# Gathers of a slot wait for the gathers of the slot ahead, in a graph network on one core

**Trace summary.** The page is one execution under the profiler, slowest core; times in us unless marked ns, Lnnn a source line. Parts: engine busy times, 40 slices in busy tenths (PEclk is TensorE's granted clock), DMA queues, the critical chain, the costliest instruction groups (busy, mean ns, idle before and its releaser), DMA issues. The chain is left out here.

```text
span 5948.4 us, 91837 instructions
## 1 busy us (share of the span) xinstructions
PE 3828.1 (64%) x24220; PEld 3323.9 (56%) x24220; DVE 3263.8 (55%) x10239; ACT 2442.6 (41%) x8504; POOL 2510.8 (42%) x2591
## 2 busy tenths in 40 slices
PE   2266666665516666666562577777777399986687
PEld 2255554554415555545451466666666399986487
DVE  5266556565706556666562366666666533342697
ACT  0265555564307555555440555555543300000255
POOL 5446665566162566556625265655663200000000
PEclk9977778787756767777775577777767599996555
DMA  3233334443122333444312233333332400000001
GB/s 63 54 80 84 83 91 100 98 101 85 42 53 70 81 85 86 100 99 101 92 44 54 60 82 83 82 81 81 82 78 50 151 2 2 2 12 12 0 3 21
DMA packets 596224, 391.01 MB, mean 66 GB/s; under 512 B 441289, under 2 KB 518209, under 8 KB 595719
## 3 DMA queue, kind: packets, MB, share of 16 engines
q1 hardware_dynamic: 392839, 156.17, 10.5%
q0 software_dynamic: 81344, 86.38, 8.9%
q10 hardware_dynamic: 121536, 142.57, 8.1%
HBM read 317.05 MB, written 67.75 MB: 65 GB/s over the span
## 5 line engine op out<-in xcount | busy, mean ns | idle before, releaser
L613 POOL DMA_INDIRECT arena<-node_table,arena x2490 | 2407.5, 967 | 1849.4 <-issue 625.6
L767 PE MATMUL ps<-arena 128*128 128x129 f32 x4980 | 1074.2, 353 | 339.1 <-DVE arena L915 124.7
L767 PEld LDWEIGHTS ps<-arena 128*128 128x128 f32 x4980 | 906.4, 255 | 441.7 <-DVE arena L915 150.4
L912 DVE TENSOR_SCALAR arena<-arena 128x128 f32<-128x128 uint16 x2490 | 883.3, 359 | 427.3 <-DMA arena<-in_attr 148.5
L883 DVE TENSOR_TENSOR arena<-ps,arena 128x258 f32<-128x258 f32 x1245 | 523.7, 421 | 892.6 <-PE ps L756 333.4
L676 ACT ACTIVATE arena<-arena 128x129 f32<-128x129 f32 x2490 | 743.1, 301 | 597.7 <-issue 332.1
L756 PE MATMUL ps<-arena 128*128 x2496 | 552.0, 359 | 182.3 <-issue 141.9
L793 PE MATMUL ps<-stage,al 128*128 128x400 bf16 x1190 | 400.4, 428 | 368.4 <-issue 223.9
L756 PE MATMUL ps<-arena,e 128*128 x2484 | 563.3, 366 | 100.0 <-issue 54.9
L1160 PE MATMUL ps<-arena 128*128 128x192 bf16 x6875 | 587.6, 247 | 56.8 <-PEq L86 40.6
L1160 PEld LDWEIGHTS ps<-arena 128*128 128x128 bf16 x6875 | 585.5, 98 | 59.0 <-issue 58.1
(11 more groups left out here) (322 smaller groups left out, 4500.8 us busy)
## 6 DMA issues: line engine op xcount, KB each, us to landing
arena<-in_attr SPq DMA_DIRECT2D x1245, 96.0 KB
arena<-slot_rows ACTq DMA_DIRECT2D x249, 320.0 KB
arena<-node_table,arena POOLq DMA_INDIRECT x2490
edge_counts<-al ACTq DMA_DIRECT2D x397, 100.0 KB
edge_counts<-stage ACTq DMA_DIRECT2D x198, 100.0 KB
arena<-edge_counts SPq DMA_DIRECT2D x24, 500.0 KB
stage<-edge_counts SPq DMA_DIRECT2D x16, 500.0 KB
residual<-arena SPq DMA_DIRECT2D x3, 800.0 KB
```

What stands on the lines that cost most here:

```text
L613: pool.indirect_dma_start(out=RING[:, t % R_SLOTS, XO:RW], out_offset=None, in_=xt_t[:, :], in_offset=bass.IndirectOffsetOnAxis(ap=IDX[:, ...
L767: ins = pe.matmul(BPS[j % 2][:, 0:AB], WOH[j % 2][:, q], RING[:, r + q, D32:D32 + AB], start=q == 0, stop=q == BT - 1)
L912: ins = dve.tensor_scalar(WOH[j % 2][:, q], iota1[:, 0:P], DZT[:, t:t + 1], PT[w % 2][:, c:c + 1], ALU.is_equal, ALU.mult)
```

**Starting point.**

- time, median of 3 runs: 5954.19 us (5941.06 to 5956.33)
- profiled execution: 5950.15 us, span 5948.4 us
- TensorE matmul busy: 3828.1 us (64%)
- VectorE busy: 3263.8 us (55%)
- GpSimd busy: 2510.8 us (42%)
- ScalarE busy: 2442.6 us (41%)
- DMA, mean: 66 GB/s

**Reference program.**

```python
def _transformer_conv(x, src, dst, edge_attr, Wq, bq, Wk, bk, Wv, bv, We, Ws, bs):
    q = x @ Wq + bq
    k = x @ Wk + bk
    v = x @ Wv + bv
    e = edge_attr @ We
    kj = k[src] + e
    alpha = jnp.sum(q[dst] * kj, axis=-1) / jnp.sqrt(jnp.float32(D))
    amax = jax.ops.segment_max(alpha, dst, num_segments=N)
    p = jnp.exp(alpha - amax[dst])
    denom = jax.ops.segment_sum(p, dst, num_segments=N)
    w = p / denom[dst]
    msg = (v[src] + e) * w[:, None]
    agg = jax.ops.segment_sum(msg, dst, num_segments=N)
    return agg + x @ Ws + bs
```

**Modification.** Before GpSimd issues the two gathers of a slot, it now also waits on the semaphore of the slot ahead, until both of that slot's gathers have landed (each counts 16 on it). The count is computed by a small function, which VectorE's `product` now uses too; what `product` waits for is the same. Nothing else is changed.

```diff
+                def landed(j):
+
+                    return 16 * BT * (l * len(range(j % LEAD, NBAT, LEAD)) + j // LEAD + 1)
+
                 def slot_free(eng, j):
 
                     if j >= RBAT:
@@ -609,6 +613,8 @@
                     st = Steps(pool, s["pst"])
                     for j in range(NBAT):
                         slot_free(pool, j)
+                        if j:
+                            pool.wait_ge(got[(j - 1) % LEAD], landed(j - 1))
                         for t in range(BT * j, BT * j + BT):
                             pool.indirect_dma_start(
                                 out=RING[:, t % R_SLOTS, XO:RW], out_offset=None, in_=xt_t[:, :],
@@ -874,7 +880,7 @@
 
                     def product(j):
 
-                        dve.wait_ge(got[j % LEAD], 16 * BT * (l * len(range(j % LEAD, NBAT, LEAD)) + j // LEAD + 1))
+                        dve.wait_ge(got[j % LEAD], landed(j))
                         dve.wait_ge(eld[j % LEAD], 16 * (j // LEAD + 1))
```

**Estimate beforehand.** The prediction took the gathers to set the pace at 3.85 us a slot: 212 us more a layer, less 55 us at its end, leaves 156 us, 468 us for three layers, so 6420 us, range 6040 to 6950.

**Effect.** The kernel now needs 23.8% more time.

The kernel became slower: 7364.9 us (7358.45 to 7381.3), against 5955.3 us before in the same comparison, a ratio of 1.2375 (95% interval 1.236 to 1.239), 1410 us more. The prediction had been 6420 us with a range to 6950. Of the runs behind the times in this text one stands apart: the kernel of the third experiment took 6555.4 us in one of its nine, at a granted clock of 1.0, where the others took 5819.5 to 5893.3 us, and the ratio given for it leaves that one out.

The account below looks back on a forecast made before the run.

Parts of the forecast that it names:

- The mechanism: In each layer's gather cycle: landing no longer hidden by the ring, gathers set the pace, 1598 us a layer, 212 more.
- the size of the landing: Between one slot's gathers and the next: landing and wake-up 1.65 us on 2.2 us of descriptors, 3.85 us a slot.
- The saving at the end of a layer: From last gather to end of aggregation: 40 us in place of 96 with the ring empty, 55 us saved a layer.
- The rival that was to make it faster: At the layer's start, spaced gathers free standing engines; landing 1.0 us, 3.2 a slot, about 5610 us; chance faster 0.13.

Follow-up runs that it names:

- the third experiment: Against the changed kernel, GpSimd waits only for the first gather of the slot ahead, on its own semaphore; 5851.6 us, ratio 0.9898 to the kernel before.

**Why the prediction was wrong.**

The measured outcome: 7364.9 us in place of 5955.3, slower by 1410. Its main cause is that the landing of a slot's two gathers, with GpSimd's restart after it, now stands in the loop that issues them: 2.46 us of idle GpSimd between one slot's gathers and the next, on top of 2.2 us for the descriptors. A slot takes 4.68 us (the first layer's gathers go from 98.1 to 2039.6 us, 415 slots), where the kernel before took 3.34, and nothing else in the layer is slower than that: 45 such slots make up the 213 us between two of its softmaxes. Four runs that change only which landing is waited for show it. Waiting for the slot two places ahead hides the landing behind one slot's descriptors: 5913.4 us, as before the change (5909.6 in the comparison of these runs). Waiting for only the first gather of the slot ahead takes 1.25 us off the wait: 3.41 us a slot and 5851.6 us. Waiting for every single gather makes it 6.17 us a slot and 9272.9 us. Keeping the wait for the first 55 slots of a layer only gives 5894.1 us.

- **The mechanism was right.** The prediction said that the ring hides the landing before the change, that the change puts it into the cycle of each slot, and that the gathers then set the pace all through. The page after shows it: VectorE's product waits 3023.0 us for gathers, and GpSimd 2665.0 us.

- **The step that failed is the size of the landing, with the wake-up after it.** The sum put it at 1.65 us (a slot 3.85 us): 1.37 us from the one place where the trace before shows an engine standing ready for a gather, VectorE's start after the end of the gather's record, and 0.28 us for other traffic, for which it had no row. It measured 2.46 us. VectorE was the wrong engine to read. In the changed kernel it starts 1.58 us after the record's end (912.70 after 911.12), close to that row, but GpSimd, which waits for the same landing, starts its next gather only 0.71 to 0.73 us after VectorE (913.43, 917.91). About every fifth slot waits longer (3.24 us ahead of 908.90, 3.27 ahead of 1907.80): the slots in which a 320 KB load of index rows is issued wait 3.20 us on average, the others 2.26, and this brings the mean to 2.46. That the load is what holds their gathers up was not tried apart. The error of 0.83 us a slot, 1245 times, is 1033 us.

- **The Trainium skill had a nearer size, though not for quite the same stretch.** The Trainium skill, "DMA: Bandwidth & Descriptors", section "Anatomy of one DMA — SWDGE (gpsimd) path", puts the fixed cost of a transfer from GpSimd, setup and completion together, at about 2.0 us, most of it the time until the last write is confirmed. An estimate worked out from that section is 2.2 + 2.0 = 4.2 us a slot. That this is nearer to 4.68 us is in part luck. GpSimd stood idle 2.16 us behind each gather where every gather waited for the one ahead, and 2.46 us behind a pair in the changed kernel, but both are longer than the landing: in the changed kernel VectorE starts some 0.7 us earlier on the same one, and where every gather waited, the landing came 2.5 us (median) after the start of a gather's record, some 1.6 us after the record's end.

- **The saving at the end of a layer was put too small, and this hid a little of the error.** With the ring run empty, 55 us a layer were to come back behind the last gather; 71, 79 and 93 us came back. The gathers of the three layers took 1644 us longer, and less 243 us for these tails that leaves 1401 us of the 1408 between the profiles.

- **The rival that was to make it faster came half true.** It held that the engines stand still while the ring is filled in a burst, 36 to 41 us at a time, and that spaced gathers would free them. They did: the first product starts at 129.3 us in place of 244.7. But its other half, a landing of 1.0 us, was off by more than a factor of two (2.46 us), and at 4.68 us a slot the first window's softmax comes only 37 us sooner (293.1 in place of 330.4), and from there each window of 45 slots takes about 213 us in place of about 145.

- **TensorE's lower clock is a consequence.** Its granted clock in the windows of the first layer fell from 0.77 to 0.56 of 2.4 GHz, while it waited with the other engines, and matmuls took longer (833 us in place of 611 for about as many). But with the wait two places ahead it was 0.76 again at the old time, and with the wait for every gather the time rose by another 1908 us, where a clock falling on to 1.2 GHz could have stretched TensorE's 1163 us a layer by some 190 (an estimate from the two clocks), 570 in the three.

**What to carry to other kernels.**

A wait for a transfer by the engine that issues the next one adds the whole landing, and its own restart, to each turn of its loop (2.46 us a slot here); what counts is not how many waits there are but whether one more piece of issuing lies between the transfer and the wait for it (here one slot, 2.5 us of descriptors, hid it all). To size such a wait, read it from the engine that will wait, or add its own restart: a row of another engine gives only the landing. And an engine with a ring of slots in hand is not free: before, the gathers had 2.5 us to do against 3.3 us a slot, so there was some 0.8 us to give away, and the wait took 2.46.

**What the runs showed that I had not expected.**

GpSimd restarts 0.7 us later than VectorE on the same landing, in each of the cycles shown.

While gathers are issued back to back (records of 0.94 us with gaps of 0.30), waits of the other engines end late, and at a fixed step: VectorE's copies came at 150.00, 192.00 and 234.05 us in the kernel before, and at 139.19, 181.19 and 223.19 with the wait two places ahead, 42.0 us apart in both, up to the end of the burst. With the wait kept for the first 55 slots only, it came later, when the following slots were gathered in a burst: ScalarE stood idle for 25.4 us up to 369.12 us. In the kernels where GpSimd paused between the slots of the first fill, the same copies were 5.44 us apart, and the first product started at 129 us; with the wait for the first gather of the slot ahead, pauses of mostly 0.5 to 0.9 us between the slots were enough. Whether the pause of GpSimd or the smaller number of gathers under way frees them (at most three in that kernel, at most four with the wait two places ahead) was not tried apart, and what it is that holds the engines stays open.

The time so freed is worth something where the gathers stay quick enough: with the wait for one gather of the two, the first softmax came at 240.7 us in place of 330.4, and although the later windows took 151 to 159 us in place of about 145, the kernel took some 1% less than before.
